# Two gated attention and mixture layers on one core: norms, routes and mixtures behind the first attention in four chunks of 448 tokens

## The chip, the cores and the metric

The kernel runs on one core of a Trainium2 chip. The metric is the device time of one launch in microseconds (us). Engines are named as in the profile: PE is the tensor engine, PEld its weight loads, DVE the vector engine, ACT the scalar engine, POOL the GpSimd engine, SP the engine that issues most DMAs.

## What is computed

`x` holds 32 batches of 56 tokens with 128 features (1792 tokens), the context 32 x 1500 x 128. The reference, cut to what matters:

```python
x = x + tanh(g_xattn[0]) * attn0(layernorm(x), ctx, ctx, bias, w_out)      # 16 heads of 8, bias per head
x = x + tanh(g_ffn[0])   * moe0(layernorm(x), router, W1, b1, W2, b2)      # 8 experts of 64, top 2, exact gelu
x = x + tanh(g_xattn[1]) * attn1(layernorm(x), ctx, ctx, scale)            # one head of 128
x = x + tanh(g_ffn[1])   * moe1(layernorm(x), router, W1, b1, W2, b2)      # 8 experts of 512, top 2, relu
```

In both mixtures a router gives 8 logits per token, the best two get weights that sum to 1, and every expert is computed for every token and weighed (zero for those not chosen). All of it is to be float32-exact in effect: matmuls run in float32, or as three products of float16 halves (high and low part of each operand).

## The kernel before, in words

The order of the work is written out by hand, one instruction stream per engine, tied by semaphores. No scheduler moves anything. The residual `resid` and `normed` lie with features on partitions and the 1792 tokens along a row. The stages are: norm 0 and the loading of queries; the first attention, 32 batches of 7 tiles (most of the program); norm 1; route 0; mixture 0; norm 2; the second attention in 16 pairs of batches; norm 3; route 1; mixture 1; the output.

A **norm** works over all 1792 tokens, step by step. PE centres them (`centre_tensor`, L363) into four PSUM banks of 512, 512, 512 and 256 columns. DVE copies them to `normed` (L389), ACT squares them (L380), PE forms variances for 14 tiles of 128 tokens (L371), ACT takes one square root for all (L384, after a table load), DVE inverts it (L391) and makes 14 diagonal matrices (L394), PE spreads these over the partitions (L375), and DVE multiplies (L398).

A **route** takes its 14 logit matmuls (L409), then a chain of 19 small DVE instructions on 128 x 112 elements in which each waits for the one before (L434 to L456), with an exponential on ACT after the thirteenth. PE turns the weights to 8 rows of 1792 tokens (L413), and DVE copies them out of PSUM (L461).

**Mixture 0** has 16 units, four pairs of experts for each of four chunks of 448 tokens. A unit is a first product (L487), a gelu on ACT (L502), a float32 matmul that spreads the two weights over the partitions (L491), a DVE product (L512), and the second product (L481), with the bias product (L479) once per chunk. Two PSUM banks each serve first products and spreads, so PE runs one unit ahead at most.

**Mixture 1** has 32 units (8 experts, 4 chunks). Each is four times three float16 products (L779), two relus on ACT (L821, L824), the low half on DVE (L865) and three float16 products back (L766), then the spread of the weight (L789, ACT copy L828). The first unit's DVE work stands behind the whole route. The output is turned on PE (L802) once all chunks are done, copied (L884) and stored in four DMAs.

POOL prepares the float16 halves of mixture 1's weights in `split_weights`: a cast (L559) and a subtraction (L561) over 4096 elements per partition, for W1 and for W2. It waits only for the DMA of these weights, which is issued on SP when the first attention ends. After it stands POOL's work for the second attention, the queries (L566 to L577).

Of the kernel before, what the change touches and what calls it, by code (L numbers as in the profile page):

```python
# [48 lines left out]
TQ = T // NQ  # L49
E = 8  # L50
# [11 lines left out]
def flamingo(nc, x, ctx_, bias, g_xattn, g_ffn, w_out, r_w0, r_b0, w1_0, b1_0, w2_0, b2_0, scale1,  # L62
             r_w1, r_b1, w1_1, b1_1, w2_1, b2_1, ident, ident16, diag4, diag4h, row_q, row_head,
             sel0, sel1, mean_w, centre_w, rank, out):
    with ExitStack() as stack:
# [5 lines left out]
        def sem(name):  # L71
# [37 lines left out]
        std = sb("std", [P, 2, TT])  # L109
# [30 lines left out]
        sel0_sb = k16_f[0:E, 0:P * (E // 2)].rearrange("e (i p) -> e i p", p=P)  # L140
# [3 lines left out]
        rt = [qbd_f[:, TT * E * i:TT * E * (i + 1)].rearrange("p (i e) -> p i e", e=E) for i in range(4)]  # L144
        rm = sb("rm", [P, 4, TT])
        wT = sc_flat[0:E, 0:T]

        sq = ptT[:, 0:T]
        diag = ptT[:, T:2 * T]
        mix = ptT[:, 2 * T:2 * T + 4 * TQ].rearrange("p (s n) -> p s n", n=TQ)  # L150

# [14 lines left out]
        w_halves = kv[0:E, :, :].rearrange("p a n -> p (a n)")[:, 0:T].bitcast(F16).rearrange("p (h n) -> p h n", h=2)  # L166
        q2 = qbd_f[:, 4 * TT * E:4 * TT * E + 4 * HALF].bitcast(F16).rearrange("p (r h u n) -> p r h u n", r=2, h=2, u=2)
        q2_whole = qbd_f[:, 4 * TT * E + 4 * HALF:4 * TT * E + 4 * HALF + PC].rearrange("p (u n) -> p u n", u=2)
# [35 lines left out]
        ln_diag = sem("ln_diag")  # L204
# [100 lines left out]
            (sel0_sb, sel0), (sel1_sb, sel1),  # L305
# [35 lines left out]
        NORM_IN = [(xT_done, NQ), (updated, B), (mixed0, NQ), (updated2, B // 2)]  # L341
# [4 lines left out]
        def norm_cols(c):  # L346

            return slice(BANK * c, min(BANK * (c + 1), T))

        def centred(c):  # L350
            bank = ps_s[:, c, :] if c < TH else ps_t[:, 0, :]
            return bank[:, 0:min(BANK, T - BANK * c)]

        def spread_std(c):
            return (ps_t[:, 1, :], ps_t[:, 2, :], ps_o[:, :], ps_m[:, :])[c][:, 0:min(BANK, T - BANK * c)]

        variances = ps_m[:, BANK - TT:BANK]

        def centre_tensor(pe, r):
            sem_in, n_in = NORM_IN[r]  # L360
            pe.wait_ge(sem_in, n_in)
            for c in range(NQ):
                pe.matmul(centred(c), centre_sb[:, :], resid[:, norm_cols(c)], start=True, stop=True).then_inc(ln_cent, 1)  # L363

        def norm_tensor(pe, r):
            if r > 0:
                centre_tensor(pe, r)
# [9 lines left out]
        def norm_scalar(act, r):  # L377
            for c in range(NQ):
                act.wait_ge(ln_out, NQ * r + c + 1)
                act.activation(sq[:, norm_cols(c)], normed[:, norm_cols(c)], ACT.Square).then_inc(ln_sq, 1)  # L380
            act.wait_ge(eps_set, 1)
            act.wait_ge(ln_var, r + 1)

            act.activation(std[:, 0, :], variances, ACT.Sqrt, bias=eps_sb[:, 0:1], scale=1.0 / D ** 2).then_inc(ln_std, 1)  # L384

        def norm_vector(dve, r):
            for c in range(NQ):
                dve.wait_ge(ln_cent, NQ * r + c + 1)
                dve.tensor_copy(normed[:, norm_cols(c)], centred(c)).then_inc(ln_out, 1)  # L389
            dve.wait_ge(ln_std, r + 1)  # L390
            dve.reciprocal(std[:, 1, :], std[:, 0, :]).then_inc(ln_inv, 1)  # L391
            dve.wait_ge(ln_inv, r + 1)
            for i in range(TT):
                dve.tensor_scalar(diag[:, P * i:P * (i + 1)], id_sb[:, :], std[:, 1, i:i + 1], None, ALU.mult).then_inc(ln_diag, 1)  # L394
            for c in range(NQ):
                dve.wait_ge(ln_out, NQ * r + c + 1)
                dve.wait_ge(ln_spread, NQ * r + c + 1)
                dve.tensor_tensor(normed[:, norm_cols(c)], normed[:, norm_cols(c)], spread_std(c), ALU.mult).then_inc(ln_done, 1)  # L398


        def four_tiles(i):

            bank = ps_s[:, i // 4, :] if i < 4 * TH else ps_t[:, 0, :]
            return bank[:, P * (i % 4):P * (i % 4 + 1)]

        def route_tensor(pe, layer):
            pe.wait_ge(ln_done, NQ * (2 * layer + 2))
            for i in range(TT):
                last = pe.matmul(ps_o[:, E * i:E * (i + 1)], normed[:, P * i:P * (i + 1)], rw_sb[:, layer, :], start=True, stop=True)  # L409
            last.then_inc(logits, 1)  # L410
            pe.wait_ge(routed, layer + 1)
            for i in range(TT):
                last = pe.transpose(four_tiles(i)[0:E, :], rt[2][:, i, :], id_sb[:, :])  # L413
# [55 lines left out]
        def mixture0_tensor(pe):  # L469
# [13 lines left out]
            for k in range(NQ * PAIRS):  # L483
# [8 lines left out]
                if k >= 1:  # L492
                    output(k - 1)
# [907 lines left out]
```

## Time and profile before

| | us |
|---|---|
| median of 3 runs | 1255.03 (1254.36 to 1261.49) |
| profiled execution | 1260.44, of it span 1258.6 |
| first attention and what is ahead of it | 0 to 764.7 |
| norm 1 and the logits of route 0 | 764.7 to 787.0 |
| rest of route 0 | 787.0 to 819.9 |
| mixture 0 | 819.9 to 874.7 |
| norm 2 and keys of the first pair | 874.7 to 894.2 |
| second attention | 894.2 to 1046.5 |
| norm 3, route 1 | 1046.5 to 1077.7 |
| mixture 1 | 1077.7 to 1251.5 |
| output | 1251.5 to 1258.6 |

Over the span PE is busy 91%, DVE 66%, ACT 64%, POOL 50%. The profiled execution lies 5.41 us over the median, within the spread of the runs shown, and its span is 1.84 us shorter than its own time. Busy shares over the whole span are dominated by the two attentions; what a stage is worth is read from its own stretch. In the page's 40 slices the granted PE clock is 9 or more tenths in the first attention and falls to 5 to 8 tenths in the slices between the attentions.

### The profile page before, as it was taken

What the parts mean: (1) busy time and instruction counts of PE and PEld (TensorE: products, weight loads), DVE (VectorE), ACT (ScalarE), POOL (GpSimd) and SP (SyncE); (2) the same over time, 40 slices, a digit from 0 to 9 for tenths busy, and PEclk for the clock granted to TensorE, in tenths of its full rate; (3) what the DMA queues carried; (4) which work ended last, traced back from release to release, by engine and by line L of the source; (5) the groups of instructions that cost most, each with busy time, mean ns of one, the idle gap of its engine ahead of it and who ended that gap; (6) DMA issues with size and microseconds to landing.
All of it is one profiled execution on the core that took longest, in us unless ns stands there. A gap on an engine that the chain in (4) does not pass through costs nothing.

```text
span 1258.6 us, 33793 instructions
## 1 busy us (share of the span) xinstructions
PE 1150.3 (91%) x13414; PEld 901.4 (72%) x13414; DVE 829.2 (66%) x2227; ACT 801.1 (64%) x1431; POOL 627.9 (50%) x602
## 2 busy tenths in 40 slices
PE   5289999999999999999999998199799997899998
PEld 4169999999999999999999985034588875344444
DVE  3267777777777777777777763823677675576776
ACT  2267777777777777777777662012556653699996
POOL 1278888888888888888888760700111000000000
PEclk8589999999999999999999997579899998799999
DMA  6754443534444444444344308700078740000001
GB/s 157 229 134 108 105 117 94 126 92 111 105 111 106 114 108 106 117 99 120 94 121 95 89 3 213 134 0 1 1 153 177 163 99 1 1 1 1 1 1 30
DMA packets 150349, 114.47 MB, mean 91 GB/s; under 512 B 30484, under 2 KB 131272, under 8 KB 150192
## 3 DMA queue, kind: packets, MB, share of 16 engines
q1 hardware_dynamic: 149808, 111.31, 36.8%
q8 instruction: 107, 1.75, 0.6%
q10 hardware_dynamic: 384, 1.00, 0.3%
q14 instruction: 50, 0.41, 0.1%
HBM read 62.76 MB, written 3.07 MB: 52 GB/s over the span
## 4 chain that ended last, share of the span: by engine, by line
PE 89%; DVE 5%; DMA 2%; ACT 1%; POOL 1%; SPq 1%; issue 1%; DVEq 0%; ACTq 0%
PE ps_t L1273 23%; PE ps_o L1288 13%; PE ps_s L1263 12%; PE ps_s L779 5%; PE ps_o L733 4%; PE ps_t L682 4%; PE ps_m L1239 3%; PE ps_m L766 3%; PE ps_o L766 3%; PE ps_s L693 3%; PE ps_t L719 2%; PE ps_m L1304 1%; PE ps_t L491 1%; PE ps_t L779 1%; PE ps_t L789 1%; PE ps_m L371 1%
## 5 line engine op out<-in xcount | busy, mean ns | idle before, releaser
L1152 DVE CUSTOM_DVE_ANT_0 sc<-ps_s,bias_sb 128x500 f32<-128x500 f32 x672 | 441.9, 674 | 197.3 <-PE ps_s L1263 193.1
L1075 ACT ACTIVATE ptT<-ps_t 125x512 f32<-125x512 f32 x672 | 382.3, 615 | 186.9 <-PE ps_t L1273 178.8
L1273 PEld LDWEIGHTS ps_t<-id_sb,sc 128*125 128x125 f32 x2688 | 401.4, 189 | 22.6 <-issue 0.2
L1273 PE MATMUL ps_t<-id_sb,sc 128*125 128x128 f32 x2688 | 404.8, 273 | 0.0
L989 POOL TENSOR_SCALAR sc<-sc,negmax 128x1500 f32<-128x1500 f32 x224 | 339.4, 1515 | 109.9 <-DVE negmax L1160 109.7
L1263 PE MATMUL ps_s<-kst,qbd 120*128 120x500 f16 (+2 forms) x672 | 257.4, 384 | 22.8 <-POOL qbd L974 22.7
L1288 PE MATMUL ps_o<-ptT,vp 125*32 125x112 f32 x6144 | 173.5, 261 | 0.0
L1288 PEld LDWEIGHTS ps_o<-ptT,vp 125*32 125x32 f32 x6144 | 142.9, 110 | 15.2
L865 DVE TENSOR_TENSOR kst<-kst 128x448 f16<-128x448 f32 x128 | 79.5, 624 | 49.4 <-ACT kst L824 49.3
L974 POOL TENSOR_TENSOR qbd<-qs,window_sb 120x280 f16<-120x280 f16 (+2 forms) x160 | 85.4, 560 | 37.1 <-DMA qs<-q_rows 37.1
L1263 PEld LDWEIGHTS ps_s<-kst,qbd 120*128 120x128 f16 (+2 forms) x672 | 67.4, 100 | 42.5 <-POOL qbd L974 23.2
L627 DVE TENSOR_TENSOR ptT<-ps_t,ptT 128x500 f16<-128x500 f32 x96 | 59.4, 672 | 29.1 <-ACT ptT L594 27.8
L779 PE MATMUL ps_s<-hl,ptT 128*128 128x448 f16 x192 | 69.3, 362 | 2.3 <-DVE sc L461 2.3
L1239 PE MATMUL ps_m<-id_sb,k 126*128 126x126 f16 x768 | 59.7, 222 | 8.2 <-POOL k L959 3.4
L821 ACT ACTIVATE kst<-ps_s,b1T 128x448 f32<-128x448 f32 x96 | 60.8, 633 | 9.4 <-PE ps_s L779 5.9
L594 ACT ACTIVATE ptT<-ps_t 128x500 f16<-128x500 f32 x96 | 50.6, 587 | 19.8 <-PE ps_t L682 19.8
L959 POOL TENSOR_TENSOR k<-kv,k 125x512 f16<-125x512 f32 x48 | 55.7, 1163 | 11.3 <-ACT k L1034 11.3
L572 POOL TENSOR_TENSOR qbd<-normed,scale_sb 128x112 f32<-128x112 f32 x16 | 6.0, 372 | 109.7 <-PE ps_s L693 109.5
L824 ACT ACTIVATE kst<-ps_s,b1T 128x448 f16<-128x448 f32 x96 | 60.1, 626 | 0.0
L1239 PEld LDWEIGHTS ps_m<-id_sb,k 126*128 126x128 f16 x768 | 51.5, 99 | 11.2 <-POOL k L959 7.2
L1040 ACT ACTIVATE hl<-ps_m 128x1008 f16<-128x1008 f16 x48 | 49.4, 1028 | 11.9 <-PE ps_m L1239 11.9
L1152 DVE DVE_READ_ACCUMULATOR2_ANT mx<- 128x1 f32 x672 | 55.6, 83 | 0.0
(188 smaller groups left out, 1572.2 us busy)
## 6 DMA issues: line engine op xcount, KB each, us to landing
kv<-in_ctx_dram SPq DMA_DIRECT2D x24, 672.0 KB
kst<-kT SPq DMA_DIRECT2D x96, 118.1 KB
kst<-hl SPq DMA_DIRECT2D x96, 118.1 KB
kvx<-in_ctx_dram SPq DMA_DIRECT2D x12, 672.0 KB
kst<-in_ctx_dram SPq DMA_DIRECT2D x12, 672.0 KB
kst<-kT SPq DMA_DIRECT2D x96, 70.9 KB
kst<-hl SPq DMA_DIRECT2D x96, 70.9 KB
normed<-in_ctx_dram SPq DMA_DIRECT2D x8, 672.0 KB
```

The lines of the kernel that those rows point to most:

```text
L766: last = pe.matmul(y1_bank(e), w2_halves[wh][:, e, f, :], halves[:, e % 2, hh, f, :], start=f == 0 and i == 0, stop=f == FK - 1 and i == 2)
L779: last = pe.matmul(hidden_bank(f), w1_halves[wh][:, e, P * f:P * (f + 1)], x_halves[:, xh, tokens(c)], start=i == 0, stop=i == 2)
L821: act.activation(whole[:, f, :], hidden_bank(f), ACT.Relu, bias=b11_sb[:, e, f:f + 1])
L865: dve.tensor_tensor(halves[:, e % 2, 1, f, :], whole[:, f, :], halves[:, e % 2, 0, f, :], ALU.subtract).then_inc(hid_low, 1)
L974: done = pool.tensor_tensor(dst, q, own, ALU.mult)
L989: pool.tensor_scalar(sc[:, s, :], sc[:, s, :], negmax[:, s:s + 1], 1.0, ALU.add, ALU.mult).then_inc(shifted, 1)
L1075: act.activation(turned(t, q), ps_t[0:KP, q, :].rearrange("p (c r) -> p c r", r=P), ACT.Exp).then_inc(probs, 1)
L1152: dve.tensor_tensor_reduce(out=sc[:, s, KT * j:KT * (j + 1)], in0=ps_s[:, j, 0:KT], in1=bias_sb[:, t, KT * j:KT * (j + 1)], scale=SCALE0, ...
L1239: last = pe.transpose(ps_kt[:, half, KE * c:KE * (c + 1)], k16[0:KE, half, D * cc:D * (cc + 1)], id16_sb[0:KE, 0:KE])
L1263: pe.matmul(ps_s[:, j, 0:KT], qbd[0:m, u, at:at + P], stack_[:, :, 0:KP], start=True, stop=True).then_inc(scored, 1)
L1273: last = pe.transpose(ps_t[0:KP, q, P * c:P * (c + 1)], sc[:, slot(n), KP * cc:KP * (cc + 1)], id_sb[:, :])
L1288: last = pe.matmul(ps_o[32 * j:32 * (j + 1), PC * i:PC * (i + 1)], vp[0:KP, at:at + 32], ptT[0:KP, ROWS * c + PC * p:ROWS * c + PC * (p + ...
```

## The change

All norms are cut in four chunks of 448 tokens and tiles of 112 tokens (16 tiles, `RT`, `TR`, `TC`). ACT squares straight from PSUM, the variances, roots and inverses are per chunk, and PE spreads the inverses with a broadcast of the inverse column as weights against the identity, so the 14 diagonals are gone. Norm 2 runs between the units of mixture 0. Route 0 has ten first products of mixture 0 behind its logits on PE, and its exponential stands behind five gelus on ACT. The spreads of mixture 0 are now two float16 products of weight halves, with a four-bank ring. The keys of the first pair are turned inside mixture 0's functions. In layer 1 the first two units are issued beside the route: their low halves stand between the route's DVE steps. Weights are turned per chunk, and the output of a chunk is turned, copied and stored while the next is computed. POOL's split waits for `routed` of route 0 and is cut into 32 instructions of 512 columns. In the diff `FIRST` is 10, `LAG` 2, `EXP_AT` 5, `PIECE` 512, `UNITS1` 32, and `CATCH` puts two weight spreads each into units 3, 4 and 5; `between` is called behind each of the route's 18 linked steps.

```diff
+RT = 2 * S
+TR = T // RT
+TC = TR // NQ
...
+        def centre(pe, r, c):
             sem_in, n_in = NORM_IN[r]
-            pe.wait_ge(sem_in, n_in)
-            for c in range(NQ):
-                pe.matmul(centred(c), centre_sb[:, :], resid[:, norm_cols(c)], start=True, stop=True).then_inc(ln_cent, 1)
+            pe.wait_ge(sem_in, n_in[c])
+            if r == 2 and c > 0:
+                pe.wait_ge(ln_out, NQ * r + c)
+            pe.matmul(centred(r, c), centre_sb[:, :], resid[:, chunk(c)], start=True, stop=True).then_inc(ln_cent, 1)
+        def variance(pe, r, c):
+            pe.wait_ge(ln_sq, NQ * r + c + 1)
+            if r == 2 and 0 < c < NQ - 1:
+                pe.wait_ge(ln_done, NQ * r + c)
+            for j, i in enumerate(tiles_of(c)):
+                last = pe.matmul(variances(r, c)[:, j:j + 1], sq[r][:, tile(i)], mean_sb[:, 0:1], start=True, stop=True)
+            last.then_inc(ln_var, 1)
+        def spread_scale(pe, r, c):
+            pe.wait_ge(ln_inv, NQ * r + c + 1)
+            for j, i in enumerate(tiles_of(c)):
+                last = pe.matmul(scale_bank(r, c)[:, RT * j:RT * (j + 1)], std[0:RT, 1, i:i + 1].broadcast_to([RT, P]),
+                                 id_sb[0:RT, 0:RT], start=True, stop=True)
+            last.then_inc(ln_spread, 1)
...
-            for i in range(TT):
-                if i % 4 == 0:
-                    pe.wait_ge(ln_sq, NQ * r + i // 4 + 1)
-                last = pe.matmul(variances[:, i:i + 1], sq[:, P * i:P * (i + 1)], mean_sb[:, 0:1], start=True, stop=True)
-            last.then_inc(ln_var, 1)
+                for c in range(NQ):
+                    centre(pe, r, c)
             for c in range(NQ):
-                pe.wait_ge(ln_diag, TT * r + min(4 * (c + 1), TT))
-                pe.matmul(spread_std(c), mean_sb[:, :], diag[:, norm_cols(c)], start=True, stop=True).then_inc(ln_spread, 1)
+                variance(pe, r, c)
+                if c > 0:
+                    spread_scale(pe, r, c - 1)
...
-            for i in range(TT):
-                dve.tensor_scalar(diag[:, P * i:P * (i + 1)], id_sb[:, :], std[:, 1, i:i + 1], None, ALU.mult).then_inc(ln_diag, 1)
+                copy_centred(dve, r, c)
...
+                invert_std(dve, r, c)
+                if c > 0:
+                    scale(dve, r, c - 1)
+            scale(dve, r, NQ - 1)
...
+        def weights_vector(dve, layer, c):
+            n = NQ * layer + c + 1
+            dve.wait_ge(wT_raw, n)
+            dve.tensor_copy(wT[:, chunk(c)], turned_weights(layer, c)[0:E, 0:TQ]).then_inc(wT_done, 1)
+            dve.wait_ge(wT_done, n)
+            dve.tensor_copy(w16[0][:, chunk(c)], wT[:, chunk(c)]).then_inc(w_high, 1)
+            dve.wait_ge(w_high, n)
+            dve.tensor_tensor(w16[1][:, chunk(c)], wT[:, chunk(c)], w16[0][:, chunk(c)], ALU.subtract).then_inc(w_low, 1)
...
+                between(step[0] - ROUTE_STEPS * layer)
...
+            for k in range(FIRST):
+                hidden(k)
+            for c in range(NQ):
+                weights_tensor(pe, 0, c)
+            for k in range(FIRST, UNITS0):
+                hidden(k)
+            for k in range(UNITS0 + LAG):
+                if k < UNITS0:
+                    spread(k)
+                if k >= LAG:
+                    output(k - LAG)
+                if k in (7, 11, 15):
+                    centre(pe, 2, (k - 7) // 4)
+                if k in (9, 13, 17):
+                    variance(pe, 2, (k - 9) // 4)
+                if k in (11, 15):
+                    spread_scale(pe, 2, (k - 11) // 4)
+            turn_keys(pe, 0, 0, 0, lambda j: None, range(0, 2))
+            centre(pe, 2, 3)
+            spread_scale(pe, 2, 2)
+            variance(pe, 2, 3)
+            pe.wait_ge(ln_done, NQ * 2 + 3)
+            turn_keys(pe, 0, 0, 0, lambda j: None, range(2, TH))
+            turn_keys(pe, 0, 0, 1, lambda j: after_keys(pe, j, 1))
+            spread_scale(pe, 2, 3)
...
+                if k == EXP_AT:
+                    route_scalar(act, 0)
...
+            pool.wait_ge(routed, 1)
...
-                pool.tensor_copy(high, src).then_inc(w_split, 1)
-                pool.wait_ge(w_split, 2 * i + 1)
-                pool.tensor_tensor(low, src, high, ALU.subtract).then_inc(w_split, 1)
-                pool.wait_ge(w_split, 2 * i + 2)
...
+                for at in range(0, E * F1, PIECE):
+                    piece = slice(at, at + PIECE)
+                    pool.tensor_copy(high[:, piece], src[:, piece]).then_inc(w_split, 1)
+                    count += 1
...
+            for k in range(UNITS1):
+                c, e = divmod(k, E)
+                for f in range(FK):
+                    up(k, f)
+                    if k in CATCH and f == 1:
+                        spread(CATCH[k][0])
...
+                if k == 2:
+                    weights_tensor(pe, 1, 0)
+                if e == 0 and c > 0:
+                    base(c)
+                if e == 3 and c > 0:
+                    turn_out(c - 1)
+                if e == 5 and c < NQ - 1:
+                    pe.wait_ge(acc_set, c + 1)
+                    if c > 0:
+                        pe.wait_ge(out_sb, c)
+                    weights_tensor(pe, 1, c + 1)
...
+            def between(step):
+                if step % 2 == 0 and step <= 4 * FK:
+                    low(*divmod(step // 2 - 1, FK))
```

The first place where the order matters is POOL behind the first attention. Before, these are its instructions from the last of the attention to the first of the second attention:

```order
L996 TENSOR_TENSOR o_sum<-o_mask 128x112 x2
L559 CAST ptT<-bias_sb 128x4096
L561 TENSOR_TENSOR bias_sb<-bias_sb,ptT 128x4096
L559 CAST bias_sb<-bias_sb 128x4096
L561 TENSOR_TENSOR bias_sb<-bias_sb 128x4096
L566 MEMSET qbd 128x512
```

In the change the same place begins so (eight such pairs for each of the two weights):

```order
L1160 TENSOR_TENSOR o_sum<-o_mask 128x112 x2
L713 CAST ptT<-bias_sb 128x512
L716 TENSOR_TENSOR bias_sb<-bias_sb,ptT 128x512
L713 CAST ptT<-bias_sb 128x512
L716 TENSOR_TENSOR bias_sb<-bias_sb,ptT 128x512
```

The four long instructions became 32 short ones, and the first now waits for the end of route 0.

The second place is PE from the logits of route 0 on. Before (`kT` is where mixture 0's weights lie, `qbd` the route's work space):

```order
L409 MATMUL ps_o<-rw_sb,normed 128x8 x14
L413 MATMUL ps_s<-id_sb,qbd 8x128 x12
L413 MATMUL ps_t<-id_sb,qbd 8x128 x2
L487 MATMUL ps_s<-normed,kT 128x448
```

And in the change:

```order
L450 MATMUL ps_s<-rw_sb,normed 112x8 x16
L534 MATMUL ps_s<-normed,kT 128x448 x2
L534 MATMUL ps_t<-normed,kT 128x448 x2
L534 MATMUL ps_s<-normed,kT 128x448 x2
L534 MATMUL ps_t<-normed,kT 128x448 x2
L534 MATMUL ps_s<-normed,kT 128x448 x2
L456 MATMUL ps_t<-id_sb,qbd 8x112 x4
```

Ten first products moved ahead of the turning of the weights (L456), which waits for the route.

The third place is ACT at the same stretch. Before:

```order
L384 ACTIVATE std<-ps_m,eps_sb 128x14
L418 ACT_TABLE_LOAD
L418 ACTIVATE rm<-rm 128x14
L502 ACT_TABLE_LOAD
L502 ACTIVATE ptT<-ps_s,b1T 128x448 x16
```

And in the change, where L470 is the route's exponential and L589 the gelu:

```order
L395 ACTIVATE std<-ps_m,eps_sb 112x4
L589 ACT_TABLE_LOAD
L589 ACTIVATE ptT<-ps_s,b1T 128x448 x2
L589 ACTIVATE ptT<-ps_t,b1T 128x448 x2
L589 ACTIVATE ptT<-ps_s,b1T 128x448
L470 ACT_TABLE_LOAD
L470 ACTIVATE rm<-rm 112x16
L589 ACT_TABLE_LOAD
```

The exponential moved behind five gelus, and one table load was added.

## Rows read from the trace of the kernel before

**Rows 1.** Windows: stretch, length, busy (instructions) of PE, PEld, DVE, ACT, POOL, PEclk, DMA.

```profile
764.70:787.00 22.30, 18.73 (x72) 12.36 (x72) 7.95 (x24) 5.04 (x7) 0.00 (x0) 0.66 1.07 282
787.00:814.30 27.30, 0.00 (x0) 0.00 (x0) 26.35 (x19) 1.50 (x2) 23.04 (x4) 0.50 0.83 152
...
819.90:836.40 16.50, 16.50 (x20) 5.46 (x20) 1.86 (x3) 1.90 (x3) 0.00 (x0) 0.50 0.00 0
836.40:874.00 37.60, 37.38 (x85) 13.66 (x84) 9.86 (x17) 8.23 (x13) 0.00 (x0) 1.00 0.00 1
874.00:894.20 20.20, 14.77 (x70) 9.51 (x71) 11.24 (x29) 6.77 (x12) 2.61 (x7) 0.83 0.00 0
...
1046.50:1066.40 19.90, 16.34 (x72) 10.88 (x72) 10.23 (x28) 7.02 (x11) 0.00 (x0) 0.80 0.01 1
1066.40:1077.70 11.30, 3.16 (x15) 1.67 (x14) 7.07 (x23) 0.21 (x1) 0.00 (x0) 0.59 0.00 0
1077.70:1089.30 11.60, 11.24 (x31) 4.34 (x32) 6.12 (x8) 8.57 (x14) 0.00 (x0) 0.56 0.00 0
1089.30:1250.10 160.80, 160.80 (x810) 74.26 (x808) 113.50 (x190) 152.60 (x275) 0.00 (x0) 1.00 0.00 1
1250.10:1258.60 8.50, 2.44 (x15) 2.04 (x14) 4.24 (x7) 0.00 (x0) 0.00 (x0) 0.68 0.38 108
```

**Rows 2.** Timeline of route 0, DVE and POOL: start, duration, engine, line, operation.

```profile
787.83 3.60 POOL L559 CAST ptT<-bias_sb 128x4096 f16<-128x4096 f32 x1 [25.64 <-DMA bias_sb<-in_L_ffn_W_dram]
787.87 3.68 DVE L436 TENSOR_TENSOR qbd<-qbd,rank_sb 128x112 f32<-128x112 f32 x1
...
791.89 7.67 DVE L438 TENSOR_TENSOR qbd<-qbd,rm 128x112 f32<-128x112 f32 x1
...
799.59 3.62 DVE L444 SCALAR_TENSOR_TENSOR qbd<-qbd 128x112 f32<-128x112 f32 x1
...
803.17 7.92 POOL L561 TENSOR_TENSOR bias_sb<-bias_sb 128x4096 f16<-128x4096 f32 x1
803.25 0.27 DVE L434 TENSOR_REDUCE rm<-qbd 128x14 f32<-128x112 f32 x1
803.55 7.67 DVE L435 TENSOR_TENSOR qbd<-qbd,rm 128x112 f32<-128x112 f32 x1
```

**Rows 3.** Timeline of route 1: first and last of its 19 DVE instructions.

```profile
1066.44 0.28 DVE L441 TENSOR_TENSOR qbd<-ps_o,rb_sb 128x112 f32<-128x112 f32 x1 [0.89 <-PE ps_o L409]
...
1071.97 0.27 DVE L456 TENSOR_TENSOR qbd<-qbd 128x112 f32<-128x112 f32 x1
```

**Rows 4.** Timeline of norm 3 and its logits: PE and ACT.

```profile
1049.70 3.18 PE L371 MATMUL ps_m<-mean_sb,ptT 128*128 128x1 f32 x28
...
1052.97 1.28 ACT L384 ACT_TABLE_LOAD   x1 [1.83 <-PE ps_m L371]
...
1055.77 3.78 PE L375 MATMUL ps_t<-ptT,mean_sb 128*128 128x512 f32 x4 [2.88 <-DVE ptT L394]
...
1062.68 3.73 PE L409 MATMUL ps_o<-rw_sb,normed 128*128 128x8 f32 x28 [0.58 <-DVE normed L398]
```

**Rows 5.** Chain that ended last, one unit of mixture 0: start, duration, what.

```profile
840.46 0.95 PE ps_m L481 x2
841.41 0.75 PE ps_s L487 x2
842.16 0.94 PE ps_t L491 x2
```

**Rows 6.** Chain at the end of route 0: turning and copying the weights.

```profile
814.34 2.72 PE ps_s L413 x12
...
817.53 2.22 DVE sc L461 x4
```

**Rows 7.** Timeline: a gelu of mixture 0.

```profile
821.75 0.63 ACT L502 ACTIVATE ptT<-ps_s,b1T 128x448 f32<-128x448 f32 x1 [7.85 <-PE ps_s L487]
```

**Rows 8.** Timeline: a float16 spread of mixture 1.

```profile
1091.16 0.55 PE L789 MATMUL ps_t<-kv,k 8*128 8x448 f16 x2
```

More of the change, by code:

```diff
@@ L378, in norm_scalar @@
             for c in range(NQ):
[L379 to L384, printed above, removed]
+                square(act, r, c)
+                if c > 0:
+                    root(act, r, c - 1)
+            root(act, r, NQ - 1)
@@ L471, in mixture0_tensor, with hidden, spread @@
             pe.wait_ge(late_in, LATES)
[L472 removed]
+            def hidden(k):
+                c, i = divmod(k, PAIRS)
+                if k >= 4:
+                    pe.wait_ge(gelu_done, k - 3)
+                pe.matmul(unit_bank(k), w10_sb[:, 2 * i:2 * i + 2, :].rearrange("p e f -> p (e f)"),
+                          normed[:, chunk(c)], start=True, stop=True).then_inc(hidden0, 1)
+            def spread(k):
+                c, i = divmod(k, PAIRS)
+                pe.wait_ge(w_low, c + 1)
+                if k < 4:
+                    pe.wait_ge(gelu_done, UNITS0 - 3 + k)
+                else:
+                    pe.wait_ge(weighted, k - 3)
+                for half in range(2):
+                    last = pe.matmul(unit_bank(k), sel0_sb[:, i, :], w16[half][:, chunk(c)], start=half == 0, stop=half == 1)
+                last.then_inc(spread0, 1)
             def output(k):
@@ new lines, in spread, with base @@
+            def spread(k):
+                c, e = divmod(k, E)
+                pe.wait_ge(w_low, NQ + c + 1)
+                if k > 0:
+                    pe.wait_ge(spread_out, k)
+                for half in range(2):
+                    last = pe.matmul(ps_t[:, 1, 0:TQ], sel1_sb[:, e, :], w16[half][:, chunk(c)], start=half == 0, stop=half == 1)
+                last.then_inc(spread1, 1)
+            def base(c):
+                pe.wait_ge(wT_done, NQ + c + 1)
+                pe.matmul(ps_t[:, 2, 0:TQ], b2_sb[:, 1, :], wT[:, chunk(c)], start=True, stop=True).then_inc(b2_sum, 1)
@@ new lines, in mixture1_vector @@
+            low_x(0)
+            route_vector(dve, 1, between)
+            weights_vector(dve, 1, 0)
+            for k in range(2, UNITS1):
+                c, e = divmod(k, E)
+                for f in range(FK):
+                    low(k, f)
+                if k == 2:
+                    start_sum(0)
+                if k <= max(CATCH):
+                    weigh(k - 2)
+                if k >= max(CATCH):
+                    weigh(k - 1)
+                if e == 0:
+                    finish(c - 1)
+                    dve.wait_ge(mixed1, c)
+                    start_sum(c)
+                if e == 4 and c > 0:
+                    copy_out(c - 1)
+                if e == 6 and c < NQ - 1:
+                    weights_vector(dve, 1, c + 1)
+                if k in (6, 7, 8):
+                    low_x(k - 5)
```

481 lines of the change are left out of this document (250 added, 231 removed).

## The prediction, made before the changed kernel ran

> **What bounds the kernel now.** I read the windows first, cut at the stage borders, then the chain of waits through them, then the timeline where an engine stood still. In both attentions PE works nearly all the time and the change leaves their order alone, so the question is what stands between and behind them: 764.7 to 894.2 and 1046.5 to 1258.6, 342 us. The reader should see three kinds of loss in [rows 1]. From 787.0 to 814.3 PE does nothing at all while DVE is "busy" 26.35 of 27.3 us and POOL 23.04. In the norms and routes (22.3, 20.2, 19.9 and 11.3 us) PE waits for short chains on ACT and DVE. And the granted clock is 0.50, the lower of its two levels, through the first 16.5 us of mixture 0, though PE is busy for all of them; the same kind of work runs at 1.00 from 836.4 on. Mixture 1 from 1089.3 on has PE busy for 160.80 of 160.80 us, with ACT close behind (152.60).
>
> The dead stretch is the largest single item. [Rows 2] show four DVE instructions of the route at 3.68, 7.67, 3.62 and 7.67 us. The same chain in route 1, with POOL idle, takes 0.27 to 0.28 each, and 5.8 us from first start to last end [rows 3]. Each of the four began just behind a long POOL instruction and ended with it. A reduce with one input took 0.27 us beside POOL [rows 2]; the four long ones read two inputs from SBUF. The loss is 22.64 - 4 x 0.28 = 21.5 us.
>
> **The change part by part.** The sum is made against the profiled execution (1260.44 us); its 1.84 us around the span stay.
>
> Start. Norm 0 stands ahead of the attention. At the lower clock its chunks give PE about as long a row of variances and spreads as before: 0, with -2 to +2 as bounds.
>
> Norm 1 and logits, 22.3 us now [rows 1]. Gone from the path: the 14 diagonals, the copy ahead of the square, and the 1.28 us table load [rows 4], which before waited for the variance and now has no wait of its own and runs beside PE. New: 32 instead of 28 passes for variances (3.18/28 = 0.11 us each, 0.9 a chunk) and for logits (3.73/28 = 0.13, 4.3 in all) [rows 4], and all logits behind the last spread on PE. DVE's four copies stand ahead of the first inverse and each waits for its square, so PE waits some 3 us once. Chunk by chunk on PE: centring 4 x 1.1 (clock mixed), wait 3, four variances and spreads at 0.9 + 0.75 (less the part done in the wait), logits 4.3, scaling and semaphores 1.5: about 20.3. **-2.0**, bounds -5 and +1 by the clock.
>
> Route 0 and mixture 0, from the end of the logits to the last output matmul: 787.0 to 874.0, 87.0 us. Costed anew. (a) Ten first products: three at 1.5 (0.75 at the full level [rows 5], doubled), seven at 0.75, waits for ACT in it, 10.9. Beside them runs the route, but its exponential stands behind five gelus (0.63 each [rows 7]) and a table load of 1.28: exp at about +7.7, routed at +9.4, so it is hidden by 1.5 us. (b) Turning the weights, 16 instead of 14: twelve took 2.72 at the lower level [rows 6], so 3.6 there and 1.8 at the upper; I take 2.6. (c) Six more first products, 4.5. (d) DVE halves the weights, three instructions of 0.55 for each of four chunks [rows 6], 6.6 us, now beside POOL's pieces. A piece is an eighth of the long ones: 0.45 and 0.99 us [rows 2]. The subtraction has two SBUF inputs and waits for up to one piece, as the rows show; the cast is not in the trace beside POOL, so its wait is 0 to 0.99. Four subtractions and half the casts at about 0.7: 4 us. PE waits some 3.6 for it behind (c). (e) Sixteen units: output 0.95 [rows 5], spread 0.55 instead of 0.94 [rows 5, 8], a bias product of 0.75 per chunk: 27.0, less 2.2 of spreads already made. (f) Three chunks of norm 2 between them, 2.5 each (0.75 + 0.9 + 0.75): 7.5. Sum 10.9 + 2.6 + 4.5 + 3.6 + 24.8 + 7.5 = 53.9, with 0.6 of semaphores 54.5. DVE has 16 products and 16 other instructions of 0.7 or less in it, under 25 us, so PE bounds it. **-32.5**, bounds -37 (no waits in (d), clock up at once) and -26.
>
> The Trainium skill, page "SBUF — State Buffer", section "Who interferes with whom", says a copy or cast in a two-port mode also takes the pair that DVE and GpSimd share, and that whichever starts second is blocked for the whole instruction. By it all four casts wait too, and the sum would be about 1.4 us higher; the reduce at 0.27 and the pairs of rows 2 agree with the blocking, but show no cast.
>
> Norm 2 and first keys, 874.0 to the first scores at 894.2: 20.2 us. Three chunks of the norm are already done. Left on PE: one chunk and one deferred spread, about 2.5, and 24 key transposes, 2.7 (twice the 2.72 of twelve in [rows 6], halved for the upper level; 5.4 at the lower). Exposed: add, square, root, inverse, scale of the last chunk, some 2.3. About 7.5. **-12.7**, bounds -14.5 and -10.
>
> POOL: the same 23.04 us of work [rows 1] begins at about 794 instead of 787.8 and is followed by the queries of the first pair. It ends near 820 to 825; first scores are due at about 846. Costs nothing; were the cover gone, each us would count. Mixture 1 needs the halves 200 us later.
>
> Norm 3 and route 1, from the last update to the first product of mixture 1: 19.9 + 11.3 = 31.2 us [rows 1]. Now the first product waits only for norm and logits: centring 3.0, wait 3, variances and spreads 5.1, scale and semaphores 1, logits 4.3, and 0.8 for clock lost in the wait: 17.2. The route (5.8), turning and splitting leave the path. **-14.0**, bounds -16.5 and -10.5.
>
> Mixture 1, first product to last: 172.4 us now. Unit 0 to 2 run at ACT's pace and have no spreads. The route's DVE steps wait for the low halves between them, at about 1.07 us of ACT for each: routed some 12 us after the first product, the halves of the weights at 16. ACT's unit 3 waits for DVE about 1.3. Three spreads come later (1.7), the turning of weights and output, six times 0.9, is now inside (5.4). Against it, the first 11.6 us now run at 0.56 of the clock [rows 1]; I take half of that loss away. Sum about 176. **+3.6**, bounds 0 and +8.
>
> Output, 8.5 us: three quarters of the turning and copying are done earlier. **-2.0**, bounds -3 and -1.5.
>
> Sum: -2.0 - 32.5 - 12.7 - 14.0 + 3.6 - 2.0 = **-59.6**. Profiled, that is 1200.8; against the median of 1255.03 it is 1195.4, so **1195**.
>
> **The rivals.** (1) *The lower clock stays.* The window 819.9 to 836.4 shows PE fully busy at 0.50 for 16.5 us. If the new order keeps it there until the units are under way, (a) costs 4, (c) 4.5 and half of (e) and (f) some 8 more: +16, 1211. For: the row. Against: the new stretch is dense in products of 128 rows, those in the row alternate with spreads of 8 rows, and norm 2 and 3 rose within a few us. Chance 0.14. The Trainium skill, page "TensorE: Matmul & The Clock Gate", Part 1, has the array go to its full rate once it is kept busy; the row disagrees there, and it decides.
>
> (2) *POOL's pieces follow DVE into the units.* If products with one PSUM input are blocked as well, each of those made before about 820 waits for a piece of up to 0.99: about ten, +8 to +10, 1204. Against: the four long ones all read two SBUF inputs. Chance 0.11.
>
> (3) *The route in layer 1 is not hidden.* DVE is behind by two weighings when the catch-up begins and PE stands in units 3 to 5: +8, 1203. For: ACT has only 5% of slack (152.60 of 160.80), so what it loses doesn't come back. Chance 0.12.
>
> (4) *Slower than before.* Mixture 1 falls to the lower clock, because the new waits at e = 3 and e = 5 on PE (`mixed1`, `acc_set`, `routed`) break its dense run. At 0.56 a matmul took 11.6/31 = 0.374 us, at 1.00 it takes 160.8/810 = 0.199 [rows 1]; a unit of 26 goes from 5.2 to 9.7, +4.5. Thirteen units at that level cancel the gain, sixteen make it 1% slower; all 32 would be +144, 1339. Against: the waits are for work that ended units ago, and the clock there is 1.00 throughout. Chance 0.02.
>
> **How the numbers follow.** Forecast 0.61, at 1195. The range takes the forecast's own bounds (terms rarely all at one end: -69 to -48) and rivals 2 and 3, and most of rival 1: 1186 to 1212. About 1% (12.5 us) is what tells a difference from none. Faster: all but rival 4 and a same-sized mishap, 0.97; within 1% 0.01; slower 0.02.
>
> **What would show it.** Right: route 0 without any DVE instruction above 1.3 us; PE at work between logits and routed; POOL's split in 32 pieces from about 794 on; first scores near 846; first product of mixture 1 some 17 us behind the last update; mixture 1 near 176 us; one short DMA at the end. Wrong: a granted clock of 0.5 through the units, DVE products over 1 us beside POOL, PE waits on `hid_low` in units 3 to 5, or any unit of mixture 1 over 5.5 us far from a chunk's border.

## The result and the profile after

The changed kernel took 1226.12 us (median of 4 runs, 1224.53 to 1229.2) against 1258.26 (4 runs, 1254.36 to 1261.84) for the kernel before on the same chip: ratio 0.9748, interval 0.9705 to 0.9792. It is faster by some 32 us; the forecast was 1195 and a gain of 60, and the time lies outside the range of 1186 to 1212. The profiled execution is the slowest of its four, 1229.2 us, with a span of 1227.4.

Cut at the same PE instructions in both traces (first centring product, last logit, first and last output product of mixture 0, first score, and so on), the stages are, in us:

| stage | before | after | difference | predicted |
|---|---|---|---|---|
| start to norm 1 | 764.7 | 768.8 | +4.1 | 0 |
| norm 1 and logits | 21.9 | 23.6 | +1.7 | -2.0 |
| last logit to first output product | 41.9 | 22.1 | -19.8 | -32.5, with the units |
| units (first to last output product) | 44.9 | 45.4 | +0.5 | in the row above |
| last output product to first scores | 20.8 | 8.2 | -12.6 | -12.7 |
| second attention | 152.4 | 151.7 | -0.7 | 0 |
| norm 3 to the first product of mixture 1 | 31.1 | 22.0 | -9.1 | -14.0 |
| mixture 1 | 172.1 | 178.8 | +6.7 | +3.6 |
| behind it | 8.8 | 6.8 | -2.0 | -2.0 |

Of the start nothing belongs to the change: in twelve more profiled executions norm 1 began at 764.6 to 767.7, whichever kernel ran. The differences sum to -31.2; without the start they are -35.3 where -59.6 was predicted, and nearly all that is missing stands in the units, the two norms and mixture 1.

The windows of the changed kernel, with the columns of [rows 1]:

```profile
768.80:792.40 23.60, 22.07 (x104) 19.40 (x104) 5.49 (x12) 5.58 (x10) 0.00 (x0) 0.58 1.09 282
792.40:814.50 22.10, 18.34 (x58) 8.91 (x58) 15.31 (x33) 12.50 (x19) 11.53 (x12) 0.89 0.96 179
814.50:830.00 15.50, 15.46 (x23) 4.29 (x24) 4.77 (x8) 0.00 (x0) 14.76 (x18) 0.50 0.00 0
830.00:848.50 18.50, 18.50 (x41) 7.66 (x40) 3.85 (x8) 2.64 (x4) 3.39 (x4) 0.53 0.00 0
848.50:859.90 11.40, 11.40 (x40) 5.53 (x39) 5.38 (x10) 0.81 (x2) 2.10 (x6) 0.85 0.00 1
...
1019.80:1041.80 22.00, 20.47 (x106) 18.88 (x106) 6.36 (x14) 4.76 (x10) 0.00 (x0) 0.62 0.00 1
1041.80:1061.80 20.00, 17.99 (x84) 8.34 (x85) 14.55 (x37) 18.35 (x34) 0.00 (x0) 0.91 0.00 1
1061.80:1069.80 8.00, 7.88 (x24) 2.29 (x22) 4.16 (x8) 2.71 (x6) 0.00 (x0) 0.57 0.00 0
```

PE is never idle for long any more, which the change set out to do. But the granted clock is 0.50, the lower level (1.2 GHz), from 814.5 on for 34 us, with PE busy 15.46 of 15.50 and 18.50 of 18.50 us. Of [rows 1] two windows answer to these: 16.5 us at 0.50, then 37.6 at 1.00. Both norms stand at about 0.6. And mixture 1 falls back to 0.57 for 8 us, behind a window in which PE stood still for 2.0 of 20 us.

The timeline of PE in the changed kernel, at the first outputs of mixture 0:

```profile
809.61 0.93 PE L545 MATMUL ps_s<-sc,k 8*128 8x448 f16 x4
810.38 0.54 PE L545 MATMUL ps_t<-sc,k 8*128 8x448 f16 x2
812.33 1.01 PE L554 MATMUL ps_m<-sc,kT 8*128 8x448 f32 x2 [1.42 <-DVE sc L462]
814.54 1.86 PE L556 MATMUL ps_m<-ptT,kT 128*128 128x448 f32 x2 [1.19 <-DVE ptT L607]
816.33 0.92 PE L545 MATMUL ps_t<-sc,k 8*128 8x448 f16 x2
```

Two short waits (1.42 and 1.19 us), and from there an output takes 1.86 us, where [rows 5] show 0.95, and a pair of spread halves 0.92, where [rows 8] show 0.55. Route 0 itself went as the change says. DVE's timeline there:

```profile
796.61 0.17 DVE L502 TENSOR_TENSOR rm<-rm 112x16 f32<-112x16 f32 x1
800.71 0.17 DVE L505 TENSOR_SCALAR rm<-rm 112x16 f32<-112x16 f32 x1 [3.92 <-ACT rm L470]
...
804.69 0.45 DVE L464 CAST sc<-sc 8x448 f16<-8x448 f32 x1
805.17 1.46 DVE L466 TENSOR_TENSOR sc<-sc 8x448 f16<-8x448 f32 x1
806.56 0.61 DVE L462 COPY sc<-ps_s 8x448 f32<-8x448 f32 x1
807.20 1.39 DVE L464 CAST sc<-sc 8x448 f16<-8x448 f32 x1
808.62 0.91 DVE L466 TENSOR_TENSOR sc<-sc 8x448 f16<-8x448 f32 x1
```

All 19 instructions of the route take 0.29 us or less, against the 3.62 to 7.67 of [rows 2]. It still waits 3.92 us for the exponential behind ACT's gelus. The halving of the weights, beside POOL's pieces, lasts 9.9 us for four chunks, from 804.04 to 813.95.

### The profile page after: what moved, and what is told of

It reads as the page before. It is cut to its first block, busy times and chain, and to the rows that moved or that the text cites. A ratio compares the mean times of both kernels' runs of the same rounds, so it can differ in the third digit from the quotient of the medians.

```text
span 1227.4 us, 34103 instructions
## 1 busy us (share of the span) xinstructions
PE 1162.0 (95%) x13540; PEld 924.6 (75%) x13540; DVE 805.8 (66%) x2198; ACT 801.8 (65%) x1443; POOL 635.0 (52%) x630
## 4 chain that ended last, share of the span: by engine, by line
PE 91%; DVE 2%; DMA 2%; ACT 1%; POOL 1%; SPq 1%; issue 1%; DVEq 0%
PE ps_t L1437 24%; PE ps_o L1452 13%; PE ps_s L1427 12%; PE ps_s L879 5%; PE ps_o L851 4%; PE ps_t L653 4%; PE ps_m L1402 3%; PE ps_o L889 3%; PE ps_m L889 3%; PE ps_s L814 3%; PE ps_t L837 2%; PE ps_m L1468 2%; PE ps_t L879 1%; PE ps_s L372 1%; PE ps_o L1461 1%; PE ps_t L900 1%
## 5 line engine op out<-in xcount | busy, mean ns | idle before, releaser
L1402 PEld LDWEIGHTS ps_m<-id_sb,k 126*128 126x128 f16 x768 | 51.9, 100 | 10.8 <-issue 5.1
```

The source lines that it names most:

```text
L1402: last = pe.transpose(ps_kt[:, half, KE * c:KE * (c + 1)], k16[0:KE, half, D * cc:D * (cc + 1)], id16_sb[0:KE, 0:KE])
```

## The experiments

Each was timed in three rounds against the kernel before on the same chip; "before" had a median of 1255.42 us beside e1 to e4, 1256.53 beside e5 to e8 and 1259.59 beside e9 to e12, so ratios are what to compare. Stage lengths are from each one's profile.

**What the one wait on POOL is worth.** e1 is the kernel before with one line more in `split_weights`:

```diff
             pool.wait_ge(w1_in, 32)
+            pool.wait_ge(routed, 1)
```

> The kernel before with one wait added: POOL starts its four long instructions only when route 0 is done. If the whole 21.5 us of the four long DVE instructions was port waiting, the ratio is 0.983 (1258 to 1237 us) and no DVE instruction of route 0 is over 0.3 us; the long POOL instructions then lie beside mixture 0, whose products have one SBUF input. If those products are blocked too (rival 2), products of 3 to 8 us appear there and most of the gain is gone (0.995 or more). This tells how much of the 32 us of the change came from this one wait.

1236.88 us, ratio 0.9826 (0.9784 to 0.9867). From the last logit to the first output it took 19.5 us instead of 41.9, less than the changed kernel's 22.1. No instruction of the route took more than 0.28 us. A product of mixture 0 that reads PSUM, beside POOL's long subtraction (797.55 to 805.48), took what the later ones take with POOL idle:

```profile
802.15 0.62 DVE L512 TENSOR_TENSOR ptT<-ptT,ps_t 128x448 f32<-128x448 f32 x1 [2.97 <-PE ps_t L491]
```

So a gain as large as the changed kernel's in this stretch comes with this one wait. What the changed kernel saves beyond it, sixteen first products ahead of the outputs and shorter spreads, the clock took back: e1's units ran at 0.89 and then 1.00 and took 42.7 us with their first products in them, the changed kernel's 45.4 without, though with three chunks of norm 2.

e2 is the reverse, the changed kernel without that wait:

```diff
-            pool.wait_ge(routed, 1)
```

> The changed kernel without POOL's wait for the route: 32 short pieces now beside norm 1 or the route. Each route instruction with two SBUF inputs then waits for up to one piece (0.6 or 1.2 us): 11 such of 19, so at most +10 us on the route, of which the first products on PE hide some 1.5; the halves of the weights get free (about -3). If the pieces are what counts: +3 to +7 us over the change (ratio to before 0.977 to 0.981). If the late start is what counts: near +15.

1223.3 us, 0.9716 (0.9674 to 0.9758), not told apart from the changed kernel's 0.9748, where I had expected 3 to 7 us more. DVE's instructions with two SBUF inputs then took up to 1.21 us in the route, but the route waits for the exponential anyway; the first output came 2.5 us later, and the units were 5 us shorter, since the clock was back at 1.00 at 832, 19 us behind the first output instead of 33. So in the changed kernel, with pieces of 512 columns and the route partly hidden, the wait is not needed; in the kernel before, the wait alone was enough. Pieces without the rest of the change were not run.

**Why the units stay at the lower clock.** e3 and e7 make the spreads of mixture 0 use all 128 rows of the array. e3 takes constants, so the route's weights are left out of mixture 0:

```diff
-  pe.matmul(unit_bank(k), sel0_sb[:, i, :], w16[half][:, chunk(c)], ...)
+  pe.matmul(unit_bank(k), full[:, 0:P], full[:, 0:TQ // 2]...broadcast, ...)   # float16 constants, 128 rows
```

> In mixture 0 the two float16 spread matmuls of each unit take constants in all 128 rows instead of 8 rows of weights and selector, same columns, same waits; so the weights are left out of the computation. Theory A (rows at work in the array raise the clock): the granted clock in the units is at its upper level within a few us of their start instead of after 34 us, and the stage from first output to last shrinks from 46 to some 33 us: -10 to -13 us. Theory B (the idle gap alone drops it and it comes back by chance or by time): no change within 2 us.

1206.74 us, 0.9598 (0.9567 to 0.9629): the units took 28.8 us instead of 45.4. e4 leaves the spreads with 8 rows and fills PE's wait ahead of the outputs with six products into a free bank:

```diff
             for k in range(UNITS0 + LAG):
                 if k < UNITS0:
                     spread(k)
+                if k == 1:
+                    pe.wait_ge(wT_done, 2)
+                    for _ in range(6):
+                        pe.matmul(ps_s[:, 2, 0:TQ], centre_sb[:, :], normed[:, chunk(0)], start=True, stop=True)
```

> Six added float32 matmuls of 128 rows and 448 columns (4.5 us at the upper level) on PE where it waits for the weights ahead of the units; nothing reads them. If the gap is what drops the clock, it stays at the upper level through the units: the units take some 33 us instead of 46, less 1 to 2 us of delay: -9 to -12 us. If 8-row spreads drop it in any case, the clock falls inside the units and the time is 0 to +3 us.

1214.58 us, 0.9646 (0.9609 to 0.9684): the units took 31.4 us, at 0.87 and 0.91 of the clock, and the stretch ahead of them 24.9. Windows of e4 over the first units:

```profile
806.00:816.00 10.00, 10.00 (x30) 4.05 (x30) 6.66 (x11) 0.70 (x2) 9.54 (x11) 1.00 0.26 50
816.00:832.00 16.00, 16.00 (x46) 6.00 (x46) 6.77 (x12) 2.09 (x3) 13.38 (x16) 0.87 0.00 0
```

In the changed kernel the clock falls at the waits ahead of the outputs and stays low for 34 us over the mix of outputs and 8-row spreads. But e4 does not show that the wait is what drops it, since its six products are also more work on all 128 rows. In e4 itself the clock fell to the lower level from 827.7 to 834.6, inside the units, with PE busy for all of these 6.9 us and no wait ahead of them. And e8, below, has no such wait, and its clock falls all the same. What the runs show is this: over the mix with 8-row spreads the upper level can be lost with no wait at all, and it comes back late; with 128-row spreads (e3, e7) it is back soon even behind the waits.

e7 spreads the real weights over 128 rows, with zeros in rows 8 to 127 of the weights' halves and of the selecting matrices, written once by POOL early on:

```diff
-  pe.matmul(unit_bank(k), sel0_sb[:, i, :], w16[half][:, chunk(c)], ...)
+  pe.matmul(unit_bank(k), sel0_all[:, i, :], w16_all[half][:, chunk(c)], ...)
...
+  pool.memset(k16_f[:, 0:P * E // 4], 0.0).then_inc(sel_zero, 1)      # ahead of the load of sel0
+  pool.memset(sc_flat[:, at:at + T // 2], 0.0).then_inc(w_zero, 1)    # for both halves
```

> The changed kernel, but the products that spread the weights of mixture 0 over the partitions take all 128 rows: rows 8 to 127 of the weights and of the selecting matrices are zero, written once by GpSimd earlier in the kernel, so that the sums are the same. In e3_spreads_full_rows, with constants in all rows, the units took 28.8 us instead of 45.4. Theory A (what counts for the clock is how many rows a product uses, whatever stands in them): the units in 28 to 32 us, the kernel some 17 us below the changed one, 1206 to 1211. Theory B (rows of zeros do no work and count as idle): the units stay at 43 to 46 us, the kernel at 1224 to 1230.

1206.18 us, 0.9587 (0.9552 to 0.9621), units 27.3 us. Rows of zeros do here what constants did in e3. Windows of e7 from its first output on:

```profile
811.00:816.00 5.00, 4.93 (x12) 2.38 (x13) 2.32 (x5) 0.00 (x0) 4.70 (x7) 0.69 0.00 0
816.00:825.00 9.00, 9.00 (x36) 4.42 (x34) 5.31 (x9) 2.09 (x3) 8.60 (x11) 1.00 0.00 0
```

The clock falls here too, at the same waits, and is back at 1.00 within 5 us.

**Why the norms got no faster.** e6 puts three products into PE's wait in norms 1 and 3:

```diff
                 variance(pe, r, c)
+                if r > 0 and c == 1:
+                    for _ in range(3):
+                        pe.matmul(ps_m[:, 0:TQ], centre_sb[:, :], resid[:, chunk(0)], start=True, stop=True)
                 if c > 0:
                     spread_scale(pe, r, c - 1)
```

> The changed kernel, but TensorE makes three products more (centring matrix with 448 columns in float32, into a bank that is free) behind the second variance product group of norms 1 and 3, where it would otherwise wait for the rows that spread the scales. Theory A (the lower clock in norm 3 is kept by TensorE's idle gaps): norm 3 to the first product of mixture 1 from 22.0 to 18 to 19.5 us, and the 32 passes of the variances from 0.18 to 0.10 us each. Theory B (the passes of few columns, bound by the loading of weights, keep it low themselves): the stage stays at 22 us or gets 1 to 3 us longer, and the kernel with it: 1226 to 1230.

1209.64 us, 0.9618 (0.9576 to 0.9659). Norm 1 with its logits took 16.6 us instead of 23.6, norm 3 up to mixture 1 15.0 instead of 22.0. (The 23.6 is not the same in every execution: norm 1 took 21.5 us in e2, e4, e5 and e7, and 23.6 in e3 and e8. So there the gain is 5 to 7 us.) PE in norm 3 of the changed kernel, from its wait on:

```profile
1022.77 1.64 PE L379 MATMUL ps_t<-mean_sb,sc 128*112 128x1 f32 x16
1025.94 2.05 PE L385 MATMUL ps_t<-id_sb,std 112*128 112x112 f32 x8 [1.53 <-DVE std L403]
1027.79 1.52 PE L379 MATMUL ps_o<-mean_sb,sc 128*112 128x1 f32 x8
...
1035.89 6.01 PE L450 MATMUL ps_t<-rw_sb,normed 128*112 128x8 f32 x32
```

and the same place in e6, with the three products at L418:

```profile
1011.26 1.64 PE L379 MATMUL ps_t<-mean_sb,sc 128*112 128x1 f32 x16
1012.76 2.50 PE L418 MATMUL ps_m<-resid,centre_sb 128*128 128x448 f32 x6
1015.10 1.04 PE L385 MATMUL ps_t<-id_sb,std 112*128 112x112 f32 x8
1015.98 0.86 PE L379 MATMUL ps_o<-mean_sb,sc 128*112 128x1 f32 x8
...
1020.23 3.22 PE L453 MATMUL ps_t<-rw_sb,normed 128*112 128x8 f32 x32
```

Ahead of the wait 16 passes take 1.64 us in both. Behind a wait of 1.53 us, 8 passes take 1.52, and the logits 6.01 for 32; with the wait filled, 0.86 and 3.22. Theory B, that such narrow passes keep the stage low themselves, fails as it was put: behind the three products they ran at the upper level to the end. But a part of it stays open. The three products fill the wait and are also work on 128 rows, and right behind the logits the clock of e6 fell in both norms, from 781.4 to 784.7 and from 1023.7 to 1027.0, with PE busy throughout. In the changed kernel the narrow passes of norm 1 did not bring it back: 0.50 from 776.7 to 792.4, with PE busy for 15.66 of 15.70 us.

**Mixture 1.** e5 moves DVE's turning of the first weights behind the third set of low halves:

```diff
             route_vector(dve, 1, between)
-            weights_vector(dve, 1, 0)
 ...
                 if k == 2:
+                    weights_vector(dve, 1, 0)
                     start_sum(0)
```

> The changed kernel, but VectorE turns the route's weights of mixture 1 (weights_vector) behind its third set of reading-out instructions (low) instead of ahead of the first. In the changed kernel TensorE waits at 1059.6 to 1061.35 us for VectorE and again for 1.51 us at 1064.9, and goes at the lower clock for some 8 us from there. Theory (the waits of mixture 1 come from this order): mixture 1 from 178.8 to 172 to 175 us, the kernel 4 to 6 us faster than the changed one, some 1220. Rival (mixture 1 is longer because it holds the wait for the route that used to lie ahead of it, whatever VectorE does first): mixture 1 stays at 177 to 180 us, the kernel at 1224 to 1228.

1229.37 us, 0.9774 (0.9738 to 0.9811): no gain, mixture 1 182.8 us. My theory fell, and mixture 1 came out over the rival's 177 to 180 too. The waits on PE in it, 1048 to 1070, against 1.38 and below in the changed kernel:

```profile
1055.44 0.92 PE L900 MATMUL ps_t<-sc,k 8*128 8x448 f16 x2 [3.04 <-DVE sc L466]
...
1061.88 4.10 PE L889 MATMUL ps_m<-kst,bias_sb 128*128 128x448 f16 x12 [1.38 <-DVE kst L1009]
```

The spread now waits 3.04 us for DVE, and the 1.38 at the low halves stays. In the executions of e2, e6, e7 and e8, with these 1.38 us too, the clock stayed up behind them and mixture 1 took 176.2 to 177.0 us; in the changed kernel, e3, e4 and e10 it fell for some 8 us (0.57, 0.50, 0.63, 0.59) and mixture 1 took 178.7 to 181.0. In e11 and e12 it fell for some 3 us, and mixture 1 took 177.1. Why is open.

**POOL's pieces beside the halving.** e8:

```diff
-            pool.wait_ge(routed, 1)
+            pool.wait_ge(w_low, NQ)
```

> The changed kernel, but GpSimd starts its pieces of the expert weights when VectorE has halved the route's weights, not when the route is done. Theory (the 9.7 us of the halving are made longer by GpSimd's pieces beside it): from the end of the logits to the first output of a unit 22.1 goes to 17 to 20 us, and the kernel is 2 to 4 us faster, some 1223. Rival (VectorE's instructions have their own length, and only the later start of the pieces is seen): 22 us stays, and the units get up to 3 us longer since the last pieces land later; 1226 to 1229.

1219.77 us, 0.968 (0.963 to 0.9729); its interval overlaps the changed kernel's, but its profile shows the step. From logits to first output 19.5 us instead of 22.1, in DVE's timeline:

```profile
801.84 0.38 DVE L464 CAST sc<-sc 8x448 f16<-8x448 f32 x1
802.26 0.61 DVE L466 TENSOR_TENSOR sc<-sc 8x448 f16<-8x448 f32 x1
802.80 0.60 DVE L462 COPY sc<-ps_s 8x448 f32<-8x448 f32 x1
```

Cast 0.38 and subtraction 0.61 without POOL; 0.45 to 1.39 and 0.91 to 1.46 beside it. The copies, which read PSUM, take 0.60 in both.

e8 tells something of the clock as well. With the halving shorter, PE's two waits ahead of the outputs are gone: PE was busy for 7.00 of the 7.00 us from 803.7 to 810.7, at 1.00. The clock fell all the same, in the second output. PE's timeline:

```profile
808.75 1.02 PE L556 MATMUL ps_m<-ptT,kT 128*128 128x448 f32 x2
809.71 0.55 PE L545 MATMUL ps_t<-sc,k 8*128 8x448 f16 x2
810.18 1.38 PE L556 MATMUL ps_m<-ptT,kT 128*128 128x448 f32 x2
811.49 0.92 PE L545 MATMUL ps_s<-sc,k 8*128 8x448 f16 x2
812.35 1.86 PE L556 MATMUL ps_m<-ptT,kT 128*128 128x448 f32 x2
```

and two windows, from the first output on:

```profile
808.80:824.80 16.00, 16.00 (x27) 4.50 (x26) 4.25 (x7) 0.00 (x0) 15.21 (x19) 0.56 0.00 0
824.80:840.80 16.00, 16.00 (x34) 6.91 (x34) 3.79 (x7) 2.63 (x4) 11.81 (x14) 0.50 0.00 0
```

The units took 44.3 us, little less than the changed kernel's 45.4. So the two waits are not needed for the fall. One of e8's four executions took 1210.47 us against 1219.24 to 1220.81 for the others, with a granted clock of 0.951 over the whole instead of 0.943. It was not profiled, but it fits a clock that now and then stays up.

**Both kernels with the clock held up.** e9 is the kernel before with three such products behind the variances of norms 1, 2 and 3 and 128-row spreads (constants, so mixture 0 lacks the route's weights); e10 is e6 and e7 together.

> The kernel before, with the two aids that raised the clock in the changed one: three products more behind the variances of norms 1, 2 and 3, and spreads of mixture 0 that use all 128 rows (constants of the centring matrix times normed values, so the route's weights are left out of mixture 0). Theory (the missing half of the gain is the changed kernel's units and norms at the lower clock): at the higher clock this kernel gains less than the changed one does, since less of it lay at the lower clock: 12 to 22 us against before, 1234 to 1244; the changed kernel with the same two aids (e10) lies 50 to 58 us under it in the terms of the prediction, whose sum was 60. Rival (the two kernels gain alike, and the prices of the prediction were wrong for other reasons): this one gains 30 us or more, and the distance to e10 stays at 30 to 38 us.

> The changed kernel with both aids, spreads over 128 rows with zeros (e7) and the three products more in norms 1 and 3 (e6). If the two gains (18 and 15 to 17 us) add, as they lie in different stages: 1189 to 1193 us, the prediction's own 1195 among its neighbours. If the clock that one raises was already raised by the other, 1200 to 1206.

e9 took 1247.14 us, 0.989 (0.9844 to 0.9937), e10 1194.37 us, 0.9487 (0.9453 to 0.9521). e9 gained 12.5 us, the foot of the 12 to 22 expected (its time lies over 1234 to 1244, as the kernel before took 1259.59 beside it), and e10 lies 1.4 us over its 1189 to 1193. e10 is 52.8 us under e9, within the 50 to 58, and the gains of e6 and e7 add nearly in full.

**The best version.** e11 is e10 with e8's wait, e12 adds `EXP_AT = 3`, ACT's exponential ahead of the fourth gelu.

> e10, and GpSimd's pieces start behind VectorE's halving of the route's weights, as in e8, where log to first output took 19.5 instead of 22.1 us. Theory (two engines' contention): 2 to 4 us under e10, 1186 to 1190. Rival: at the higher clock the units wait for the last pieces or their landing, and nothing is left: within 1 us of e10.

> e11, and ScalarE's exponential of route 0 ahead of its fourth gelu instead of its sixth. In e7 VectorE waited 4.71 us for it while ScalarE still had gelus to do from 794.2 to 795.6 us. Theory (the route is bound by that wait): the route done some 1.5 us earlier, the kernel 1 to 2 us under e11. Rival (the gelus that come later make the first products wait, which are then behind the weights): no difference or up to 1 us more.

e11 took 1189.95 us, 0.945 (0.9417 to 0.9483), 4.4 under e10; the intervals overlap, but all four times of e11 (1188.43 to 1191.63) lie under all four of e10 (1193.25 to 1196.46). e12 took 1188.78, 0.9439 (0.94 to 0.9478), not told apart from e11: the wait for the exponential fell from 3.76 to 2.25 us, but the turning of the weights stands behind ten first products on PE, so DVE then waited 3.26 us for PE instead of 1.75:

```profile
789.77 0.17 DVE L512 TENSOR_SCALAR rm<-rm 112x16 f32<-112x16 f32 x1 [2.25 <-ACT rm L477]
...
794.68 0.61 DVE L469 COPY sc<-ps_t 8x448 f32<-8x448 f32 x1 [3.26 <-PE ps_t L463]
```

Windows of e12, the units first:

```profile
802.30:828.10 25.80, 25.75 (x103) 13.64 (x102) 13.19 (x24) 3.44 (x6) 24.61 (x29) 1.00 0.30 57
828.10:836.30 8.20, 7.39 (x60) 6.44 (x58) 5.32 (x11) 4.39 (x10) 4.54 (x10) 1.00 0.01 2
```

With 128-row spreads and the halving undisturbed, the clock stays at 1.00 through the first outputs, where e8 with 8-row spreads lost it. Both beat both kernels: the one before by 70 and 71 us, the changed one, by the ratios, by some 37 and 39.

## Why the prediction missed

The mechanisms were mostly right; the clock at which the new stretches run was not. The steps in order:

- **Start, second attention, tail:** 0, 0 and -2.0 predicted, nothing, -0.7 and -2.0 measured.
- **Norm 1, predicted -2.0, measured +1.7; norm 3, -14.0, measured -9.1.** The failed step is "clock mixed": I priced variances and logits from [rows 4] (0.11 and 0.13 a pass) and allowed, in norm 3, 0.8 us for clock lost in the wait. The passes behind the wait took 0.19 each. e6 shows the price: 7.0 us in norm 3 and 5 to 7 in norm 1, and with the clock up they come to -16.1 and -5.3, beyond both predictions. The terms of norm 1 as written also add to 19.8 and not to 20.3, which would make it -2.5.
- **Route 0 and mixture 0, predicted -32.5, measured -19.3.** This is the failed term. (a) to (d), up to the first output, came out near their sum: 21.6 predicted, 22.1 measured. The halving took 9.9 us on DVE, 3.4 more than e8's, where (d) has 6.6 and 4 for POOL's pieces, and PE's two waits for it sum to 2.6, where I took 3.6. (e) and (f), 32.3 us, were priced wholly from rows at the upper level, and took 45.4, with the clock at the lower level for 34 of them. e7, nearly all of it at the upper level, took 27.3, so the counts were right, even a little high. The reason given against rival 1, that the new stretch is dense in products of 128 rows, overlooked that with sixteen first products taken out in front, the units keep only outputs and norm 2 beside their 8-row spreads. e8 shows that this mix loses the clock without a wait.
- **Last output to first scores, -12.7:** measured -12.6.
- **Mixture 1, +3.6:** +6.7, and +4.1 to +4.9 in the executions where the clock stayed up. PE's waits for DVE in the first 40 us, 3.2 us in the changed kernel, had been priced on ACT, at 1.3; the clock behind them cost the rest. Rival 3 came in part.
- **Rival 1 is what happened, for longer than I priced it.** It was given 0.14 and +16 us in mixture 0 alone. Its first half did not come: (a) took 10.8 us and (c) 4.6, as priced, so the 8.5 us it puts there were not lost. For half of (e) and (f) at the lower level it takes 8 us, where half of their 32.3 would be 16. Measured, the clock cost 18.1 us in the units (45.4 against e7's 27.3), 12 to 14 in the norms (e6) and 2 to 3 in mixture 1. [Rows 1] had the evidence: 16.5 us at 0.50 with PE fully busy, among 8-row spreads too, and 0.66 in norm 1. They also had 37.6 us at 1.00 behind it, with first products among the outputs and spreads.
- **Rival 2 is false:** products with one PSUM input took 0.60 beside POOL's pieces.

The range failed for the same reason. The three losses are all of the clock and came together, and I had treated them as independent. That this clock is what was lost is shown by e6, e7 and e10; what makes it fall where it does is not.

Of POOL and DVE the Trainium skill, page "SBUF — State Buffer", section "Who interferes with whom", has casts contend with POOL too. The trace agrees: all four took longer, 0.45, 1.39, 0.70 and 0.69 us against 0.38 in e8, while the trace of before held no cast to show it. Together that is 1.7 us, nearer to the 1.4 I took than to twice as much. Of the clock the Trainium skill, page "TensorE: Matmul & The Clock Gate", Part 1, has activity release the lower rate. The trace agrees where products use all rows (e7: from the wait to 1.00 within 5 us) and disagrees for the changed kernel's units, 34 us busy at 0.50 and 0.53.

## What to carry to other kernels

Price a matmul at the level of the clock that its new neighbours will leave it, not at that of the row it is copied from: here the same units took 31.4 us (e4) or 45.4. Look at where a new order leaves many small products among few full ones, behind a wait (here 1.2 to 1.5 us) above all, but not only there: products on all 128 rows brought the clock back, 8-row spreads and one-column variances did so late or not at all, and in e8 the clock fell over the 8-row mix with no wait. So closing the wait alone is no cure. A few dummy products in the wait, or zero rows that make a small product a full one, cost next to nothing and gave 32 us together (e10). And where one long instruction of POOL blocks DVE, try the single wait first: by the ratios, e1 gives two thirds of what the large change gives.

## What was new about the hardware

- In norm 3 a pass took 0.10 us ahead of a wait of 1.53 us and 0.19 behind it; with the wait filled by three 128-row products it took 0.11.
- Rows of zeros count as use: 27.3 us for the units in e7, 28.8 in e3 with constants.
- Work that is slow to raise the clock can keep it for a while: in e4 the same 8-row mix ran at 1.00 up to 827.7, in e6 the variances and logits behind the filled wait stayed at 0.11 and 0.10 us a pass.
- It can also lose it with PE never idle: in e8 at 810.7, behind 7.00 of 7.00 us busy at 1.00, and in e4 at 827.7.
- How long the clock then stays low over such work differed: 6.9 us in e4, 20 in e2, 31 in e8, 34 in the changed kernel. What decides it is not settled.
- The same wait of 1.38 us in mixture 1 was followed by the lower clock in some executions and not in others. That is 2 to 3 us in the spread of this kernel's times.
